# Where the load of the next head's queries stands in the DMA queue of an eight-head attention kernel

### What is the reference?

```python
def gnn(x, adj, Wq, Wk, Wv, Wout):        # n = 1354, d = 256, h = 8
    q = (x @ Wq).reshape(h, n, d)
    k = (x @ Wk).reshape(h, n, d)
    v = (x @ Wv).reshape(h, n, d)
    a = jnp.einsum('hnd,hmd->hnm', q, k) * d ** (-0.5)
    a = a + adj + adj
    mask = adj == 0.0
    a = jnp.where(mask, -1000000.0, a)
    a = jax.nn.softmax(a, axis=-1)
    a = jnp.where(mask, 0.0, a)
    out = jnp.einsum('hnm,hmd->hnd', a, v)
    out = out.transpose(1, 0, 2).reshape(n, h * d)
    return out @ Wout

y = layernorm(x + gnn(x, adj, Wq, Wk, Wv, Wout))
```

### What was edited?

The load of the next head's queries is taken out of tile 8 of SyncE's loop, where it stood behind the transfers of group 3, the output weights and the edge rows of that tile. It is put into tile 7, behind the edge rows and in front of the wait for group 3 and its transfers. Its own wait, for the last query tile of the old head to be split, is the same.

```diff
                     sp.wait_ge(biased, i + 1)
                     sp.dma_start(edge[b][:, :], escr[(i + EDGES) % TILES, :, :]).then_inc(e_loaded[b], 16)
+                if t == 7 and h < H - 1:
+                    sp.wait_ge(q_ready, TILES * (h + 1))
+                    sp.dma_start(qraw[:, :, 0:N], qscr[:, :, (h + 1) * N:(h + 2) * N]).then_inc(q_loaded, 16)
                 if s == TOGETHER[j] - 1:
                     sp.wait_ge(blocked, i + 1)
                     shuffle(GROUPS * h + j)
...
                     if t == 7:
                         sp.wait_ge(wo_ready, h + 1)
                         load_wout(h + 1)
-                    if t == 8:
-                        sp.wait_ge(q_ready, TILES * (h + 1))
-                        sp.dma_start(qraw[:, :, 0:N], qscr[:, :, (h + 1) * N:(h + 2) * N]).then_inc(q_loaded, 16)
```

### What does the profiler show before the change?

One profiled execution on the slowest core, in us unless ns is written; L12 is line 12 of the kernel. 1 busy time (PEld: TensorE's weight loads), 2 busy tenths in 40 slices (PEclk: granted clock), 3 DMA queues, 4 the chain that ended last, 5 costly groups with the idle time before them and its releaser, 6 DMA issues.

```text
span 1062.5 us, 14541 instructions
## 1 busy us (share of the span) xinstructions
PE 947.7 (89%) x5588; PEld 861.0 (81%) x5588; DVE 599.1 (56%) x822; ACT 512.5 (48%) x557; POOL 307.2 (29%) x394
## 2 busy tenths in 40 slices
PE   7999996767979997999899989979997999899865
PEld 6999974645978997899789888978997899789855
DVE  6212323035766676666667756666676666666743
ACT  4333321345555555555466546455565565465520
POOL 0000000114523531362336134523532361336100
PEclk9999998788999998999899989989998999899966
DMA  8459987638887785969686977787795979667641
GB/s 290 209 209 319 319 277 269 262 134 230 199 230 154 206 203 175 198 192 207 182 238 153 245 176 191 207 225 161 211 202 171 216 180 224 171 171 158 157 69 52
DMA packets 222073, 213.58 MB, mean 201 GB/s; under 512 B 178802, under 2 KB 197792, under 8 KB 218602
## 3 DMA queue, kind: packets, MB, share of 16 engines
q1 hardware_dynamic: 214836, 199.53, 67.1%
q0 software_dynamic: 7168, 13.13, 6.1%
HBM read 110.70 MB, written 42.29 MB: 144 GB/s over the span
## 4 chain that ended last, share of the span: by engine, by line
PE 59%; DMA 13%; SPq 10%; DVE 7%; issue 5%; ACT 3%; POOL 2%; DVEq 0%; POOLq 0%; ACTq 0%
PE ps L864 24%; PE ps L843 23%; SPq L360 7%; DMA qraw<-q_spill 6%; PE ps L877 5%; PE ps L817 5%; DMA edge<-in_adj 5%; SPq L292 2%; PE ps L828 2%; DMA v_spill<-v_out 2%; DVE absent L646 1%; DVE edge L649 1%; DVE pt_lo L702 1%; ACT pt_hi L570 1%; POOL q_hi L443 1%
## 5 line engine op out<-in xcount | busy, mean ns | idle before, releaser
L552 ACT ACTIVATE prob<-prob,nmin 128x1354 f32<-128x1354 f32 x88 | 125.8, 1430 | 283.5 <-DVE nmin L672 283.5
L864 PE MATMUL ps<-pt_hi,v_hi 128*128 128x256 f32 (+3 forms) x880 | 255.4, 290 | 3.9 <-DVE pt_lo L702 3.8
L864 PE MATMUL ps<-pt_hi,v_lo 128*128 128x256 f32 (+3 forms) x880 | 255.0, 290 | 0.0
L864 PE MATMUL ps<-pt_lo,v_hi 128*128 128x256 f32 (+3 forms) x880 | 254.9, 290 | 0.0
L843 PE MATMUL ps<-k_hi,q_hi 128*128 128x512 f32 x528 | 204.4, 387 | 54.8 <-POOL q_lo L446 46.8
L843 PE MATMUL ps<-k_lo,q_hi 128*128 128x512 f32 x528 | 202.1, 383 | 0.0
L843 PE MATMUL ps<-k_hi,q_lo 128*128 128x512 f32 x528 | 200.1, 379 | 0.0
L864 PEld LDWEIGHTS ps<-pt_hi,v_hi 128*128 128x128 f32 (+1 forms) x880 | 167.8, 191 | 4.6 <-issue 4.6
L864 PEld LDWEIGHTS ps<-pt_lo,v_hi 128*128 128x128 f32 (+1 forms) x880 | 167.8, 191 | 0.0
L864 PEld LDWEIGHTS ps<-pt_hi,v_lo 128*128 128x128 f32 (+1 forms) x880 | 167.5, 190 | 0.0
L843 PEld LDWEIGHTS ps<-k_hi,q_hi 128*128 128x128 f32 x528 | 104.3, 198 | 75.5 <-POOL q_lo L446 51.0
(11 more groups left out here) (82 smaller groups left out, 1213.5 us busy)
## 6 DMA issues: line engine op xcount, KB each, us to landing
edge<-e_spill SPq DMA_DIRECT2D x85, 677.0 KB, 7.1
pt_lo<-turned SPq DMA_DIRECT2D x288, 88.0 KB, 3.2
kraw<-k_spill SPq DMA_DIRECT2D x8, 1354.0 KB, 6.2
qraw<-q_spill SPq DMA_DIRECT2D x8, 1354.0 KB, 8.5
v_spill<-v_out SPq DMA_DIRECT2D x10, 1024.0 KB, 4.6
vraw<-v_spill SPq DMA_DIRECT2D x8, 1280.0 KB
pt_lo<-turned SPq DMA_DIRECT2D x72, 132.0 KB, 3.9
pt_lo<-turned POOLq DMA_DIRECT2D x96, 88.0 KB, 3.7
```

Source lines behind the costliest of these rows:

```text
L552: nc.scalar.activation(prob[b][:, 0:N], prob[b][:, 0:N], ACT.Exp, bias=nmin[:, b:b + 1], scale=-1.0, accum_out=dsum[:, b:b + 1]).then_inc( ...
L864: last = nc.tensor.matmul(o_ps[:, d, 0:c], v2[a][0:rows, k, d * P:(d + 1) * P], p, start=k == 0 and n == 0, stop=k == TILES - 1 and n == 2)
```

### How long did it take before?

| | before |
|---|---|
| median of 3 runs | 1064.25 us |
| the profiled execution | 1064.26 us |
| its span | 1062.5 us |
| granted TensorE clock, mean of the span | 0.945 |
| TensorE matmuls busy | 947.7 us (89%) |
| VectorE busy | 599.1 us (56%) |
| ScalarE busy | 512.5 us (48%) |
| GpSimd busy | 307.2 us (29%) |
| chain that ended last, by line | TensorE scores L843 23%, attention L864 24%; the SyncE queue at L360 7%; the DMA of the queries 6% |
| SyncE's DMA queue | 67.1% of the 16 DMA engines' span |

### Did it help?

New time over old: 0.963, so faster.

| | before | after |
|---|---|---|
| median | 1063.97 us (4 runs) | 1023.09 us (4 runs) |
| lowest to highest | 1059.97 to 1065.36 us | 1020.79 to 1028.92 us |
| the profiled execution, its span | 1064.26, 1062.5 us | 1028.92, 1027.1 us |
| granted TensorE clock, mean | 0.945 | 0.968 |

After over before is 0.963, with a 95% interval of 0.9582 to 0.9679: 40.9 us less.

The account below looks back on a forecast made before the run. The prediction took TensorE to be the engine the others wait for, except at the seven head borders. At most 53 us removed, less 10 and 4 coming back, gave 39 us, so 1025 us, range 1010 to 1046.

Parts of the forecast that it names:

- the early wait would hold nothing up: SyncE's queue in tile 7: the load's condition holds at 390.45 us, before group 3's transfers start at 393.18.
- the queries would land some 9 us behind their issue: Load of the next head's queries: landing near 400 us instead of 413.7, before TensorE wants them at 409.8.
- the wait for the queries would go, 38 us: TensorE at the seven borders between heads: its standstill for the split queries, 37.8 us in seven waits, is removed.
- a slow score tile hangs on the wait, 7 x 2.1 = 15 us: First score tile behind each border: 5.83 us against 3.69 undisturbed, so 2.1 us more a border goes with the wait.
- a new wait of 1.4 us would appear in front of the projection: TensorE behind each border's first score tile: a wait for the split product, about 1.4 us, 10 us in seven.
- the transfers would land late behind the queries, 4 us: Group 3's transfers share the DMA engines with 1.35 MB: up to a microsecond too late on average, 4 us in all.
- The rival: At the borders: doubled transfers land near 417 us, TensorE stands 8.7 us; 1087 us; slower by over 0.5%: chance 0.05.

### Why was the prediction right, and where a term was off?

The main cause: before the change TensorE stood 5.4 us at each of the seven borders between heads (37.8 us) for the next head's queries, and its clock fell to half meanwhile, so that the score tile behind the wait took 5.5 to 6.7 us instead of 3.9. The load of the queries had been issued behind the twelve block transfers, which bring a turned tile's blocks into place, and behind the output weights and an edge load (the bias rows of a later tile). Issued ahead of all these, the queries are split 3.1 to 4.8 us before TensorE comes to them, and both costs are gone. Of 51 us so removed, 11 came back as a new wait.

- **That the early wait would hold nothing up: right.** At the second border the queries' buffer came free and the load was issued at 386.11 us; the transfers could start only at 388.80. At all seven borders the load was 2.7 us ahead of them.
- **That the queries would land some 9 us behind their issue, near 400 us on the clock of the trace before: not so, but without a cost.** The load took 13.8 us (median of seven), 12.9 at the second border, which is near 403.5 on that clock. TensorE wanted them at 409.8.
- **That the wait for the queries would go, 38 us: right.** 37.8 us in the trace before, none in the seven borders after. With the load in the same tile but behind the transfers, the wait was 16.3 us and the kernel took 1038.3 us; with it behind four of the twelve, 14.2 us and 1036.7 us; in front of all, none and 1023.1 us. The time goes with what is left of the wait, not with how early the load is issued. So of the 40.9 us gained some 26 came from no longer standing behind the output weights and the edge load, and some 14 from passing the transfers.
- **That a slow score tile hangs on the wait, 7 x 2.1 = 15 us: right in kind, 13 us in size, and it is the clock.** The 2.1 us took 5.83 us from the start to the end of a tile against 3.69 to the start of the next work; measured alike, the undisturbed tile takes 3.9, and the seven tiles took 13.1 us less after the change. With the late load kept and TensorE given 42 matmuls to fill the wait at each border, the granted clock stayed at 1.00 where it had fallen to 0.50, that is to 1.2 GHz, the score tile took 3.97 us, and the kernel 1052.6 us against 1064.8. The Trainium skill ("TensorE: Matmul & The Clock Gate", section "Part 1: The HAM clock gate (the "warmup" mystery)") puts it the same way: a clock gate passes half of the pulses unless the array has been busy. The traces agree: 0.50 behind the idle wait, 1.00 behind the filled one.
- **That a new wait of 1.4 us would appear in front of the projection, 10 us in all: right in kind and size.** The projection multiplies by the output weights and needs the attention's product split into a high and a low part. Its waits for that split grew from 22.1 to 33.3 us, 11.2 more. With the product split ahead of the normalisation in the last tile of a head, the wait was gone at six of the seven borders, 0.2 us at the last, and the kernel took 1007.0 us, 16.1 less than the changed kernel.
- **That the transfers would land late behind the queries, 4 us: not so.** That is the term that was mis-sized. Their issues did stretch, at the second border from 10.21 to 13.13 us, but they ended at 401.93 us and ScalarE read what they brought at 405.42, with no idle time before it; nor did it wait for them at any other border. The term should have been nothing. The effect itself exists: with the load behind four of the twelve, ScalarE stood 15.7 us for the transfers, nearly all of it at six of the seven borders.
- **A term was missing: the clock behind the new wait.** Behind two of the seven new waits in the profiled execution, of 1.91 and 1.73 us, the clock fell for some 3 us. From that wait to the head's next one it took 23.97 and 23.93 us there, and 22.41 to 22.44 us at the others: 1.5 us each, 3 us together, in the slowest of the four executions. The other three had a mean granted clock of 0.969 to 0.972 against 0.968, so they may have had fewer such stretches; no trace of them shows it.

The sum by the traces is 37.8 + 13.1 - 11.2 - 3.0 = 36.7 us, where the two spans differ by 35.4; 1.3 us stay unplaced, and so does what is left of the 5.5 us between 35.4 and the 40.9 of the medians. The forecast of 39 is closer to 40.9 than its terms deserve, and that is luck: it counted 2 us too much for what would go and 1 us too little for the new wait, took off 4 us that were not lost, and left out the 3 us of slow clock.

The rival, that transfers doubled in time would make TensorE stand longer than before, needed their issues to take 20 us and end near 413 us on the clock of the trace before; they took 13.13 us there, and 13.1 to 15.1 over the seven borders.

### What carries over to other kernels?

Where the busiest engine stands for a load, look at what stands ahead of that load in the queue and when its own condition is met; if the condition is met earlier, and what it would pass is needed later, the order is free to change. Price the wait with the slow stretch behind it (here 5.4 + 1.9 us), and read at once what the engine needs next, since that becomes the new wait: here the split product, one small reordering and another 16.1 us. Try the parts of a move apart: here moving the load out of the later tile, still behind the transfers, gave some 26 us, and passing the transfers the other 14. How early a load must be issued can't be read from its best landing time: the same 1.35 MB took 6.1 us issued behind all twelve transfers and 14.1 us issued behind four of them.

### What did the runs show that I had not expected?

- A load issued 7.9 us earlier, counted to TensorE's need (behind four of the transfers instead of behind all twelve), landed no sooner: 14.1 us from issue to landing behind four, 13.8 in front of all twelve, 6.1 behind all twelve, 8.2 in the kernel before. In the kernel after it was issued at 386.11 us, 5.1 us behind 1.28 MB of values and 4.0 us behind an edge load. The Trainium skill ("DMA: Bandwidth & Descriptors", section "Queues, rings and completion order") says that each DMA engine takes the descriptors of a ring in order; that would make the load queue behind them. The DMA packets of the trace agree for the first part of the landing: from its issue until 387.6 us none of the load's size (5416 bytes) started, while the values' packets of 1024 bytes did. Of the 384 packets of that size, its own 256 and the edge load's 128, 344 had started by 393.0 us; the last 40 ran beside the transfers' packets of 256 bytes and ended at 397.6. By these packets both the queue ahead and the small transfers beside it stretch the landing; no run took either away to show how much each does.
- Waits as short as 1.73 us, in a stretch where TensorE was otherwise busy, can be followed by a slow clock, but need not be: 1.80 us at the first border wasn't, 1.91 and 1.73 at the fourth and fifth were. The stretches around the fourth in the trace of after (columns as above):

```profile
592.00:596.00 4.00, 4.00 (x23) 1.00 0.98 350
596.00:600.00 4.00, 2.09 (x12) 0.83 0.56 231
600.00:604.00 4.00, 4.00 (x28) 0.74 0.33 57
604.00:608.00 4.00, 4.00 (x23) 1.00 1.08 187
```

- When GpSimd's split of the queries fell together with VectorE's split of the keys, both slowed. With the load behind the transfers, at the second border, GpSimd took 1.04 and 1.59 us instead of 0.73 each, and the keys' three pieces 4.20 us instead of 3.11. The early load avoids that at the second border, as the first split is over at 400.63 us and the keys' begins at 402.90, but not at all of them. The keys' three pieces at the second and at the fourth border of the trace of after, and GpSimd beside the latter:

```profile
402.90 3.11 DVE L660 TENSOR_TENSOR k_lo<-kraw,k_hi 128x1024 fp32r<-128x1024 f32 x3
...
589.96 3.66 DVE L660 TENSOR_TENSOR k_lo<-kraw,k_hi 128x1024 fp32r<-128x1024 f32 x3
...
589.99 1.79 POOL L446 TENSOR_TENSOR q_lo<-qraw,q_hi 128x256 fp32r<-128x256 f32 x1
```

- The size of the new wait goes with that collision. VectorE splits the keys ahead of the product, so what is lost there comes back in front of the projection. Over the seven borders the keys' split took 3.52, 3.11, 3.11, 3.66, 3.45, 3.11 and 3.17 us, and the new wait was 1.80, 1.36, 1.40, 1.91, 1.73, 1.37 and 1.45 us: the three long waits stand at the three borders where the keys' split was slowed most, and the clock fell behind two of them. They are also the borders where the queries landed last, 14.1 to 14.4 us behind their issue. No run moved one without the other.
